# A decoder layer on eight cores: weights of output and context joined, causal strips zeroed by GpSimd, a new prologue

## The chip, the cores and the metric

The kernel runs as one program on the 8 NeuronCores of a Trainium2 chip. Each core has TensorE (PE in the rows), VectorE (DVE), ScalarE (ACT), GpSimd (POOL) and SyncE (SP), each working through its own instructions in order, with semaphores between them. The metric is the device time of one execution in microseconds (us), set by the slowest core; lower is better. The cores don't talk to each other.

## What is computed

One decoder layer in float32 on x of shape (2, 1024, 256), with a context of (2, 77, 256). Each of the three parts adds to x.

```
x = x + attn_block(layernorm(x))
#  attn_block: xn = ln(x)*g+b; q,k,v = xn @ qkv_w + qkv_b   (16 heads of 16)
#              a = softmax(causal(q k^T / 4)) v ; attn = a @ out_w + out_b ; x1 = x + attn
#              xs = ln(x1)*g1+b1 ; vs = 0
#              8 times: u = tanh(attn @ w_ctx + xs @ w_x + b_inl)
#                       vs = vs + 0.1*(u - xs - vs) ; xs = xs + 0.1*vs
#              x2 = x1 + xs ; x2 + gelu(ln(x2)*g2+b2 @ ff_w1 + ff_b1) @ ff_w2 + ff_b2
x = x + cross_attention(layernorm(x), ctx)      # 16 heads, 77 keys, biases bq, bk, bv, bo
x = x + tree_ffn(layernorm(x))                  # 8 trees of depth 7, hard routing, silu
```

The term `attn @ w_ctx` (the recurrence's context) is the same in all eight steps.

## The kernel before

**Sharing out.** Four cores share a batch row. A core owns every fourth token, 256 tokens in two tiles of 128 (`NT` = 2), and computes keys and values of all 1024 tokens (`x_nat`, `KEYS` = 8 tiles) itself. Features are two tiles of 128 (`KT` = 2). All engines' programs are written out by hand in one function, `layer`, and the order of the source is the order of execution.

**Prologue** (L286 to L300, L622 to L688, L928 to L1000). SyncE and ScalarE issue the loads: own_x, four pieces of `x_nat` of two tiles each, the three parts of `wqkv`, `vec` (all per-feature vectors). VectorE takes statistics (L637, L639) and normalises (L647), first own_x, then the key tiles. TensorE turns them (L939, L946), ScalarE scales them into `xn_t` (L465, L431), whose first 256 columns are the own tokens. Then TensorE multiplies queries (L988), and keys (`keys_of`, L961).

**Search of row maxima, with attention behind it.** A loop over 23 slots `j` on TensorE. In slots 0 to 15 `search_upper(j)` (L1012, two matmuls of 512 keys) and `search_lower(j)` (L1031) multiply head j's rounded queries and keys; VectorE adds the causal mask and takes the row maximum of each (L695 and L700), and the next head's upper search waits for that. The maxima of four heads are turned (L1040), kept by ScalarE (L489) and copied by a DMA (L491) into a row of the queries' operand `q2`. The same slots hold what is left of the keys (`keys_of(n, k)`), the values (`values_of`, L978), and from slot 6 on two attention steps `s` each: `scores(s)` (L1060), `hide(s)` (L1068: matmuls of the identity with a mask that add -1e30 to a strip of 32 queries per head), exp on ScalarE (L499), and one slot later `weigh` (L1081) with the values. Even steps have alternate banks of PSUM from step 22 on, odd steps one bank.

GpSimd meanwhile computes the low parts of queries and keys (L354, L361), places queries by head (L367), and then `base`, `ahead2`, `sel`, `wx_step` (L385 to L394), and late in attention `xk_apart` (L398). SyncE copies high and low parts into `q2` and `k2` behind it.

**After attention.** VectorE divides, adds the value bias, and turns into `o_t` (L716 to L740). TensorE multiplies by `out_w` in both orientations (L1137 by token, L1143 by feature); ScalarE keeps the second as `ctx_own` with its bias (L541), TensorE multiplies that by `w_ctx` (L1168, 16 matmul records), ScalarE keeps it (`c_sb`, L546). The norm of the sum becomes the first state (L764), and the recurrence starts (L1186). Then feed forward, cross attention (`cross_max`, `cross_norm`, L827 to L853), and the trees.

TensorE runs idle products of zeros (`keep_warm`, L929) where it would rest.

## Time and profile before

| | us |
|---|---|
| median of 3 runs | 177.0 (176.82 to 177.28) |
| the profiled execution | 176.75 |
| its slowest core (6), first to last instruction | 174.9 |
| its fastest core (2) | 172.0 |

Busy on core 6: TensorE 156.5 us (90%), VectorE 119.3 (68%), ScalarE 93.0 (53%), GpSimd 30.1 (17%). The chain of work that ended last goes through TensorE for 70% of the span and VectorE for 15%. Busy shares are averages over stages with different limits, so the stages are read one by one, each from the timeline of core 6. A row of the timeline has start, duration, engine, line of the source, operation, written and read names, shapes, count, and in brackets the idle time ahead of it and what ended that. A float32 matmul of the source is mostly two records.

### The profile page before, as it was taken

Reading aid. Unit: us, or ns where it says so; the run is one execution under the profiler, and the core shown is the slowest. Engines: PE = TensorE matmul, PEld = TensorE weight load, DVE = VectorE, ACT = ScalarE, POOL = GpSimd, SP = SyncE. Lnnn points to the kernel's source line nnn. Section 1 sums busy time; section 2 is a strip of 40 time slices with the busy share of each in tenths; the row PEclk is TensorE's granted clock in tenths of the full one; section 3 lists DMA queues with packets and bytes.
Section 4 is the critical chain, followed back from the end, with each engine's and each line's share of the span. In section 5 each row is a group of like instructions: output and inputs, shape, how many; then the busy total and the mean of one; then the engine's idle time right before and its main releaser. Section 6 shows DMA issues by size and latency. Waiting matters only on the chain.

```text
span 174.8 us, 3154 instructions; the slowest of 8 cores (172.0 to 174.9 us)
## 1 busy us (share of the span) xinstructions
PE 156.5 (90%) x1162; PEld 118.1 (68%) x1167; DVE 119.3 (68%) x285; ACT 93.0 (53%) x187; POOL 30.1 (17%) x41
## 2 busy tenths in 40 slices
PE   7729979999999769997999989999899969999994
PEld 2328535777677448655889965888466635999993
DVE  6886357786878880209477779996859976384772
ACT  2231584736455265772877775687424534375350
POOL 7520029999000000600000003000300000000000
PEclk9975999999999999999999999999999999999999
DMA  5856954856565500003999900000000000000001
GB/s 141 137 187 175 299 207 104 186 131 153 128 149 121 124 1 0 4 0 133 315 279 292 394 36 0 2 0 0 0 0 4 0 4 0 0 2 4 0 0 60
DMA packets 6158, 16.49 MB, mean 94 GB/s; under 512 B 1488, under 2 KB 2304, under 8 KB 5248
## 3 DMA queue, kind: packets, MB, share of 16 engines
q1 hardware_dynamic: 5328, 15.33, 32.3%
q10 hardware_dynamic: 784, 0.95, 1.6%
q8 instruction: 9, 0.15, 0.4%
q0 software_dynamic: 32, 0.02, 0.1%
q14 instruction: 5, 0.04, 0.1%
HBM read 11.26 MB, written 0.26 MB: 66 GB/s over the span
## 4 chain that ended last, share of the span: by engine, by line
PE 70%; DVE 15%; DMA 5%; ACT 4%; issue 2%; ACTq 2%
PE psum L1186 9%; PE psum L1060 6%; DMA wqkv<-in_wqkv 5%; PE psum L1012 5%; PE psum L922 5%; PE psum L1081 5%; PE psum L924 4%; PE psum L923 4%; PE psum L978 4%; PE psum L1206 4%; PE psum L1213 4%; PE psum L961 3%; PE psum L929 3%; PE psum L988 2%; DVE psum L695 2%
## 5 line engine op out<-in xcount | busy, mean ns | idle before, releaser
L695 DVE CUSTOM_DVE_ANT_0 psum<-psum,causal 128x1024 f32<-128x1024 f32 x16 | 19.9, 1243 | 4.7 <-PE psum L1012 4.7
L499 ACT ACTIVATE prob_wide<-psum 128x1024 f32<-128x1024 f32 (+3 forms) x16 | 13.8, 864 | 14.8 <-PE psum L1068 13.3
L929 PE MATMUL psum<-blank 128*128 128x512 bf16 x66 | 18.2, 409 | 1.5 <-DVE minus L632 1.2
L1186 PE MATMUL psum<-state,wx_step 128*128 128x128 f32 x128 | 16.7, 283 | 0.5 <-DVE state L780 0.3
L1186 PEld LDWEIGHTS psum<-state,wx_step 128*128 128x128 f32 x128 | 15.4, 191 | 1.7 <-DVE state L783 1.1
L1060 PE MATMUL psum<-q,k 97*128 97x512 f32 (+7 forms) x64 | 13.5, 326 | 1.8 <-ACT prob_wide L499 1.5
L1060 PEld LDWEIGHTS psum<-q,k 97*128 97x128 f32 x64 | 10.9, 189 | 5.9 <-ACT prob_wide L499 2.7
L700 DVE CUSTOM_DVE_ANT_0 psum<-psum,causal 128x512 f32<-128x512 f32 x16 | 11.5, 717 | 4.9 <-PE psum L1031 4.9
L419 ACT ACT_TABLE_LOAD x10 | 12.8, 1283 | 3.3 <-issue 3.1
L1012 PE MATMUL psum<-k_hi,q_apart 128*128 128x512 f32 x32 | 11.1, 427 | 2.9 <-DVE row_max L695 2.2
L929 PEld LDWEIGHTS psum<-blank 128*128 128x128 bf16 x71 | 7.1, 103 | 8.7 <-issue 2.6
L809 DVE TENSOR_TENSOR wt_lo<-wt,wt_hi 128x1024 fp32r<-128x1024 f32 x8 | 9.6, 1224 | 1.1 <-ACT wt_hi L576 1.0
L922 PE MATMUL psum<-wt_hi,masked_hi 128*128 128x256 f32 x32 | 9.6, 301 | 0.0
L909 DVE SCALAR_TENSOR_TENSOR masked<-psum,silu 128x512 f32<-128x512 f32 x8 | 5.5, 692 | 6.0 <-PE psum L1329 6.0
L922 PE MATMUL psum<-h_hi,wt_hi 128*128 128x256 f32 x32 | 9.2, 287 | 0.3 <-DVE h_lo L864 0.3
L1012 PEld LDWEIGHTS psum<-k_hi,q_apart 128*128 128x128 f32 x32 | 5.1, 188 | 6.4 <-issue 5.5
L613 ACT ACTIVATE masked_hi<-masked 128x512 fp32r<-128x512 f32 x8 | 5.1, 634 | 7.9 <-PE psum L924 6.6
L1081 PE MATMUL psum<-prob_wide,vq 128*32 128x256 f32 (+3 forms) x128 | 8.9, 351 | 0.1
L924 PE MATMUL psum<-h_hi,wt_lo 128*128 128x256 f32 x32 | 8.9, 278 | 0.0
L923 PE MATMUL psum<-h_lo,wt_hi 128*128 128x256 f32 x32 | 8.9, 278 | 0.0
L923 PE MATMUL psum<-wt_lo,masked_hi 128*128 128x256 f32 x32 | 8.9, 278 | 0.0
L924 PE MATMUL psum<-wt_hi,masked_lo 128*128 128x256 f32 x32 | 8.9, 278 | 0.0
(159 smaller groups left out, 362.1 us busy)
## 6 DMA issues: line engine op xcount, KB each, us to landing
wt<-in_wt SPq DMA_DIRECT2D x4, 1024.0 KB, 16.9
k<-k_hi SPq DMA_DIRECT2D x16, 128.0 KB
w<-in_w SPq DMA_DIRECT2D x2, 1024.0 KB, 8.1
wx<-in_wx SPq DMA_DIRECT2D x1, 1024.0 KB, 11.4
q<-q_hi SPq DMA_DIRECT2D x16, 64.0 KB
k<-k_lo SPq DMA_DIRECT2D x8, 128.0 KB
wo<-in_wo SPq DMA_DIRECT2D x1, 768.0 KB, 8.5
x_nat<-in_x_nat ACTq DMA_DIRECT2D x2, 256.0 KB, 7.1
```

Of the source, the lines that this page charges most:

```text
L419: act.activation(unused[:, column:column + 1], eps, function)
L499: act.activation(prob_of(s, q0), scores_of(s, q0), ACT.Exp, scale=SCALE).then_inc(prob_ready, 1)
L695: dve.tensor_tensor_reduce(scores, scores, causal[:], 1.0, LOW, ALU.add, ALU.max, accum_out=row_max[:, j // 4, j % 4, 1:2]).then_inc(upper ...
L700: dve.tensor_tensor_reduce(bank(lower_bank(j)), bank(lower_bank(j)), causal[:, HALF:SEQ], 1.0, LOW, ALU.add, ALU.max, accum_out=row_max[:, ...
L922: pe.matmul(out, rounded(w_hi), rounded(x_hi), start=start, stop=False, skip_group_check=True)
L923: pe.matmul(out, rounded(w_hi), rounded(x_lo), start=False, stop=False, skip_group_check=True)
L924: return pe.matmul(out, rounded(w_lo), rounded(x_hi), start=False, stop=stop, skip_group_check=True)
L929: pe.matmul(bank(at), blank[:, 0:P], blank[:], start=True, stop=True)
L1012: mm = pe.matmul(bank(6 + c), q_apart[:, m, j % HT, P:T], rounded(k_hi[:, m, c * HALF:(c + 1) * HALF]), start=True, stop=True)
L1060: pe.matmul(place[:, i], k2[0:97, 2 * qd + i, kt * P:(kt + 1) * P], q2[0:97, 2 * qd + i, :, q0:T], start=s % 2 == 0 or i == 0, stop=False, ...
L1081: mm = pe.matmul(psum[32 * h:32 * h + 32, 4, q0:T], vq[:, kt, 4 * qd + h], prob_of(s, q0)[:, h // 2, h % 2], start=s % KEYS == 0, stop=s % ...
L1186: mm = pe.matmul(bank(2 + t)[:, m * P:(m + 1) * P], wx_step[:, k, m * P:(m + 1) * P], state[:, n % 2, t, k], start=False, stop=m == KT - 1 ...
```

## The change

Six edits, all in `layer` and in the host's preparation of its inputs.

1. *Prologue.* The host puts each core's own tokens first within every four, so that the own tokens are every fourth column of the keys' `xn_t`. The own tokens' normalisation, transposes and scaling go; `own_x` is loaded later and only its statistics are taken. ScalarE normalises the pieces 0 and 2, VectorE 1 and 3. The query product is split in two, one half before search and one in slot 0.
2. *Slots.* Keys left over move from slots 0 to 3 to slots 1 to 4, values from slots 2 to 7 to slots 3 to 7. Odd steps alternate between two banks from step 22 on.
3. *Strips.* The mask is no longer added by TensorE. GpSimd multiplies the 32-column strips of each step's exp by 0 or 1, as 32-bit integers, and `weigh` waits for it (`prob_hidden`).
4. *Joint weights.* In slot 16 TensorE multiplies `out_w` by `w_ctx` (`wo_ctx`) and the bias `bo` by `w_ctx`. The recurrence's context is then `o_t` times `wo_ctx`, between the matmuls of the output product; `ctx_own` goes.
5. *Cross values.* `bv` is added once to the 77 values (VectorE) and not to each quotient. `xk_apart` moves from GpSimd to VectorE.
6. *Cross attention.* The fourth maximum goes ahead of the first norm, and the norms of the first 128 tokens become one.

```diff
-            sp.dma_start(own_x[:], a["own_x"]).then_inc(own_in, 16)
             sp.dma_start(x_nat[:, 0:2], ...)
             sp.dma_start(x_nat[:, 4:6], ...)
             sp.dma_start(wqkv[:, 1], a["wqkv"][:, 1]).then_inc(w_in[1], 16)
+            sp.dma_start(causal[:, HALF:SEQ], a["causal"]).then_inc(causal_in, 16)
+            sp.dma_start(own_x[:], a["own_x"]).then_inc(own_in, 16)
+            sp.dma_start(wqkv[:, 2], a["wqkv"][:, 2]).then_inc(w_in[2], 16)
             sp.wait_ge(xk_in[3], 16)
-            sp.dma_start(causal[:, HALF:SEQ], a["causal"]).then_inc(causal_in, 16)
-            sp.dma_start(wqkv[:, 2], a["wqkv"][:, 2]).then_inc(w_in[2], 16)
+            sp.wait_ge(w_in[0], 16)
...
+            def normal_keys(p):                                   # ScalarE
+                act.wait_ge(n1_rs, INVERTED[p] + 1)
+                for kt in (2 * p, 2 * p + 1):
+                    act.activation(x_nat[:, kt], x_nat[:, kt], ACT.Identity, bias=offset[:, kt:kt + 1],
+                                   scale=rs[:, NT + kt:NT + kt + 1]).then_inc(n1_done_act, 1)
...
+            def hide(s):                                          # GpSimd, behind wx_step
+                qd, kt, q0 = step_of(s)
+                pool.wait_ge(prob_ready, s + 1)
+                strips = prob_of(s, q0)[:, :, :, 0:STRIP].rearrange("p a e n -> p (a e) n").bitcast(I32)
+                pool.tensor_tensor(strips, strips, seen[:].to_broadcast([P, 4, STRIP]), ALU.mult).then_inc(prob_hidden, 1)
...
             def weigh(s):
-                pe.wait_ge(prob_ready, s + 1)
+                pe.wait_ge(prob_hidden, s + 1)
...
             high_keys(1)
             keep_queries(0, q_lo, q_whole)
+            keep_keys(0, k_lo, k_whole)
+            keep_keys(1, k_lo, k_whole)
+            act.wait_ge(q_ps, 2)
             keep_queries(1, rounded(q_hi), q_high)
             keep_queries(1, q_lo, q_whole)
-            keep_keys(0, k_lo, k_whole)
-            keep_keys(1, k_lo, k_whole)
...
-                if j < 4:
-                    keys_of(2 + j // 2, j % 2)
-                for i in {2: (0,), 3: (1,), 4: (2, 3), 5: (4, 5), 6: (6,), 7: (7,)}.get(j, ()):
+                if j == 0:
+                    queries_of(1)
+                elif j < 5:
+                    keys_of(2 + (j - 1) // 2, (j - 1) % 2)
+                for i in {3: (0,), 4: (1,), 5: (2, 3), 6: (4, 5), 7: (6, 7)}.get(j, ()):
                     values_of(i // 2, i % 2)
...
                 if j == HEADS:
-                    keep_warm(2, 5)
+                    joint_weights()
+                    joint_bias()
...
+            def context(k, t):
+                for m in range(KT):
+                    mm = pe.matmul(bank(2 + t)[:, m * P:(m + 1) * P], wo_ctx[:, k, m * P:(m + 1) * P],
+                                   o_t[:, k, t * P:(t + 1) * P], ...)
...
             cross_max(2)
-            cross_norm(0)
             cross_max(3)
-            cross_norm(1)
-            cross_norm(2)
+            cross_norm(0, 0, 0, 2)
+            cross_norm(1, 1, 0, 1)
+            cross_norm(2, 1, 1, 2)
             cross_res(0)
-            cross_norm(3)
             cross_res(1)
```

TensorE from the middle of slot 3 to slot 5, before (L961 keys, L978 values, L1031 lower search, L1012 upper search, L1040 the turned maxima):

```order
L961 MATMUL psum<-xn_t,wqkv 128x512
L978 MATMUL psum<-wqkv,xn_t 128x256 x2
L1031 MATMUL psum<-k_hi,q_apart 128x512
L1012 MATMUL psum<-k_hi,q_apart 128x512 x2
L978 MATMUL psum<-wqkv,xn_t 128x256 x4
L1040 MATMUL psum<-ident,row_max 8x128
L1031 MATMUL psum<-k_hi,q_apart 128x512
L1012 MATMUL psum<-k_hi,q_apart 128x512 x2
L978 MATMUL psum<-wqkv,xn_t 128x256 x4
```

The last key product (L961) stands in slot 3, and slots 4 and 5 hold two value blocks each. The same place after (L978 is now the keys, L997 the values, L1037 upper and L1056 lower search, L1065 the turned maxima):

```order
L978 MATMUL psum<-xn_t,wqkv 128x512
L997 MATMUL psum<-wqkv,xn_t 128x256 x2
L1056 MATMUL psum<-k_hi,q_apart 128x512
L1037 MATMUL psum<-k_hi,q_apart 128x512 x2
L978 MATMUL psum<-xn_t,wqkv 128x512
L997 MATMUL psum<-wqkv,xn_t 128x256 x2
L1065 MATMUL psum<-ident,row_max 8x128
L1056 MATMUL psum<-k_hi,q_apart 128x512
L1037 MATMUL psum<-k_hi,q_apart 128x512 x2
L997 MATMUL psum<-wqkv,xn_t 128x256 x4
```

The last key product has moved to slot 4, in front of the turned maxima, and a value block has moved back. GpSimd from `base` on, before:

```order
L385 TENSOR_SCALAR base<-own_x,mom,rs_own 128x256 x2
L389 TENSOR_TENSOR base<-base,rows 128x512
L390 TENSOR_TENSOR ahead<-own_x,rows 128x512
L392 CAST sel<-sel_f 128x256
L394 TENSOR_SCALAR wx_step<-wo 128x512
L398 TENSOR_SCALAR xk_apart<-xk,vec 128x2x77 x4
```

And after, up to the first strips (32 such rows in all):

```order
L393 TENSOR_TENSOR ahead<-own_x,rows 128x512
L395 CAST sel<-sel_f 128x256
L397 TENSOR_SCALAR wx_step<-wo 128x512
L406 TENSOR_TENSOR prob_wide<-prob_wide,seen 128x4x32
L406 TENSOR_TENSOR prob_late<-prob_late,seen 128x4x32
```

The strips stand behind the same list as before, and `xk_apart` is gone from it. TensorE from the output product to the recurrence, before:

```order
L1137 MATMUL psum<-wo,o_t 128x256 x2
L1143 MATMUL psum<-o_t,wo 128x256 x2
L1137 MATMUL psum<-wo,o_t 128x256 x2
L1143 MATMUL psum<-o_t,wo 128x256 x2
L1158 MATMUL psum<-ident,xh 128x128 x4
L1168 MATMUL psum<-ctx_own,wo 128x128 x8
L1186 MATMUL psum<-state,wx_step 128x128 x64
```

And after:

```order
L1173 MATMUL psum<-wo,o_t 128x256 x2
L1179 MATMUL psum<-o_t,wo_ctx 128x128 x4
L1173 MATMUL psum<-wo,o_t 128x256
L1179 MATMUL psum<-o_t,wo_ctx 128x128 x2
L1173 MATMUL psum<-wo,o_t 128x256
L1179 MATMUL psum<-o_t,wo_ctx 128x128 x2
L1197 MATMUL psum<-ident,xh 128x128 x4
L1214 MATMUL psum<-state,wx_step 128x128 x64
```

No product stands between the turned norm and the recurrence any more.

## Rows read from the trace of the kernel before

**Rows 1.** The cores: span and mean granted clock.

```profile
core 2: 172.0 us, clock 1.000
...
core 6: 174.9 us, clock 0.980
```

**Rows 2.** Timeline of core 6, prologue: start, duration, engine, line, operation, releaser.

```profile
11.80 0.33 SPq L291 DMA_DIRECT2D causal<-in_causal  x1
...
12.27 3.78 PE L988 MATMUL psum<-xn_t,wqkv 128*128 128x256 f32 x8 [3.58 <-DMA wqkv<-in_wqkv]
...
14.64 0.74 DVE L647 TENSOR_SCALAR x_nat<-x_nat,mom,rs 128x256 f32<-128x256 f32 x2
...
23.33 0.70 PE L1012 MATMUL psum<-k_hi,q_apart 128*128 128x512 f32 x2 [0.64 <-ACT k_hi L438]
```

**Rows 3.** Core 6 by stretches: busy time per engine, granted clock, DMA share, GB/s.

```profile
12.30:16.00 3.70, 3.70 (x9) 2.84 (x10) 2.94 (x11) 0.29 (x1) 0.00 (x0) 0.50 0.80 176
```

**Rows 4.** Timeline of core 6: the search.

```profile
24.06 1.23 DVE L695 CUSTOM_DVE_ANT_0 psum<-psum,causal 128x1024 f32<-128x1024 f32 x1 [0.39 <-PE psum L1012]
...
26.25 1.23 DVE L695 CUSTOM_DVE_ANT_0 psum<-psum,causal 128x1024 f32<-128x1024 f32 x1 [0.90 <-PE psum L1012]
...
43.41 0.73 PE L1012 MATMUL psum<-k_hi,q_apart 128*128 128x512 f32 x2
...
60.46 1.23 DVE L695 CUSTOM_DVE_ANT_0 psum<-psum,causal 128x1024 f32<-128x1024 f32 x1 [0.23 <-PE psum L1012]
```

**Rows 5.** The chain that ended last, core 6: start, duration, engine and line.

```profile
19.83 2.65 PE psum L961 x6
...
33.23 1.73 PE psum L978 x8
```

**Rows 6.** Timeline of core 6: GpSimd.

```profile
24.27 1.27 POOL L354 TENSOR_TENSOR q_lo<-q_lo,q_hi 128x512 f32<-128x512 f32 x1 [12.96 <-ACT q_lo L445]
...
31.75 2.56 POOL L361 TENSOR_TENSOR k_lo<-k_lo,k_hi 128x512 f32<-128x512 f32 x2
...
42.48 1.50 POOL L394 TENSOR_SCALAR wx_step<-wo 128x512 f32<-128x512 f32 x1
```

**Rows 7.** Timeline of core 6: copy of the maxima, first scores, first weighting.

```profile
35.40 1.20 ACTq L491 DMA_DIRECT2D q<-max_rows  x1
...
38.35 0.76 PEld L1060 LDWEIGHTS psum<-q,k 97*128 97x128 f32 x4 [0.59 <-issue]
...
42.78 0.16 PEld L1081 LDWEIGHTS psum<-prob_wide,vq 128*32 128x32 f32 x8 [0.35 <-ACT prob_wide L499]
```

**Rows 8.** GpSimd groups, forms apart: busy us, mean ns of one, idle before.

```profile
L385 POOL TENSOR_SCALAR base<-own_x,mom,rs_own 128x256 f32<-128x256 f32 x2 | 2.4, 1220 | 0.1
...
L407 POOL TENSOR_TENSOR ahead<-res,rows 128x256 f32<-128x256 f32 x2 | 1.4, 725 | 16.9 <-DVE xh L752 16.9
```

**Rows 9.** Timeline of core 6: after the search.

```profile
64.09 0.61 PE L929 MATMUL psum<-blank 128*128 128x512 bf16 x2
...
65.56 0.81 PE L1060 MATMUL psum<-q,k 97*128 97x384 f32 x4 [0.86 <-ACT prob_wide L499]
...
72.50 0.30 PEld L1060 LDWEIGHTS psum<-q,k 97*128 97x128 f32 x2 [0.38 <-ACT prob_late L499]
...
78.47 0.51 DVE L736 STREAM_TRANSPOSE parted<-psum 128x128 f32<-128x128 f32 x2 [4.38 <-PE psum L1081]
```

**Rows 10.** Timeline of core 6: from the norm to the recurrence.

```profile
83.99 1.37 DVE L764 TENSOR_SCALAR state<-psum,g_scaled,b_scaled 128x128 f32<-128x128 f32 x4
...
84.31 1.95 PE L1168 MATMUL psum<-ctx_own,wo 128*128 128x128 f32 x16
```

**Rows 11.** Timeline of core 6: the last statistics of cross attention.

```profile
144.83 0.18 DVE L746 BATCH_NORM_AGGREGATE mv<-st 128x2 f32<-128x6 f32 x1
```

**Rows 12.** Timeline of core 6: normalisation of own_x beside a memset of GpSimd.

```profile
4.17 1.83 POOL L336 MEMSET vq<- 128x2048 f32 x1
...
5.40 1.44 DVE L647 TENSOR_SCALAR xn<-own_x,mom,rs 128x256 f32<-128x256 f32 x2
```

367 lines of the change are left out of this document (189 added, 178 removed).

## The prediction, made before the changed kernel had run

> **What bounds the kernel now.** I read the list of cores first, then the chain that ended last, then the timeline around each place that the edit touches. Core 6 sets the time: a span of 174.9 us at a mean clock of 0.98, where core 2 took 172.0 at 1.00 [rows 1]. The clock is lost in the prologue: core 6 runs its query product at half of it (0.50, which is 1.2 GHz) after TensorE had stood idle for 3.6 us for the query weights [rows 2, 3], and the first upper search matmul starts at 23.33 [rows 2].
>
> From there on the stages have different limits. The search for the row maxima is a ring between TensorE and VectorE: the step from one head's upper maximum to the next is 2.19 us where nothing else is in the way (24.06 to 26.25), and 2.43 on average over fifteen heads (24.06 to 60.46) [rows 4]. The excess comes from heads whose slot TensorE fills with key and value products. The steps of attention (exp, then weighting) share those slots and continue to 78.47, where VectorE turns the last sums [rows 9]. Then comes a latency chain up to the first recurrence matmul at 86.26 [rows 10], the recurrence, the feed forward, the cross attention (a VectorE chain that ends with the statistics that end at 145.0 [rows 11]) and the tree stage, which TensorE fills. I call the start of the first upper search matmul S; a time "S+n" is relative to it.
>
> **The prologue.** Before, the core's own 256 tokens go through statistics, normalisation, transposition and scaling first, and the query product waits for its weights (12.27) ahead of all key work: the last key tile is normalised at 15.38, the last key products run from 19.66, S is 23.33 [rows 2]. After, tokens are permuted so that the own ones are every fourth column of the keys' tile: the separate path goes (4 transposes, 2 scalings, 2 normalisations), ScalarE normalises half of the tiles, and one query half follows the first key product. The last x piece lands at 11.8 at the latest (SyncE's next issue there waited for it [rows 2]); it is now issued ahead of vec. I take 11.2. Statistics 1.1, root, reciprocal and offset 0.5, two tiles on ScalarE 1.0: 13.8. Eight transposes 0.9, scaling 0.8, a query half 0.86, two key products 0.86 each (a product is two of the records that take 0.43 apiece; six are issued in 2.65 [rows 5]), rounding 0.7, with some overlap: S = 18.8 at 2.4 GHz. At 1.2 GHz for the matmuls among them S is 21.8, since TensorE still has gaps ahead of the last transposes. The spread of 2.9 between cores 2 and 6 [rows 1] has the same size and the same cause. For the slowest core I take 20.5: a gain of **2.8**, bounds 1.0 and 4.6.
>
> **The search up to the first weighting.** The second query half takes the key product's place in slot 0, so all key products come one slot later, and so do the values, now two blocks each in slots 6 and 7 (one before). A key product is 0.86, a value block 0.86 (eight value records, two blocks, are 1.73 [rows 5]). Slots 0 and 1 have room; slot 2 loses its value block and falls to 2.19. Slots 6 and 7 grow to 3.1 and 3.6, so the first weighting is due at S+20.1, where before it came at 42.78, S+19.45 [rows 7]. That is +0.6.
>
> The larger item is what the weighting waits for. The strips of the causal mask were added by TensorE ahead of exp; now GpSimd multiplies them after exp, and weighting waits for that. GpSimd works through a list in order, and it is a full one: it began at 24.27 and finished the scaled recurrence weights at 43.98, S+20.65, with one wait of a microsecond [rows 6]. The strips stand behind that. The list's last key subtraction was ready at S+9.7 (33.03 minus 23.33). After, the fourth key block is multiplied in slot 4 rather than slot 3: slot 4 starts near S+9.0, with search and product the block is there at S+10.3, rounded and copied by S+11.75. So that subtraction ends at S+13.0, and the 9.67 us behind it (34.31 to 43.98, all unchanged) end at **S+22.7**. A strip step has 128 elements per partition: two-input GpSimd rows are 0.72 for 256 and 1.28 for 512 elements, a slope of 0.55 per 256, which extrapolates to 0.45; bounds 0.28 (the slope alone) and 1.22 (the dearest row of 256 elements) [rows 6, 8]. The two first strips are done at S+23.7, their weighting at S+24.2. Before, slot 8 began at 43.41, S+20.1 [rows 4]. Cost: **+4.1** (3.5 to 5.6).
>
> Part of this stall falls earlier: the row of maxima is copied by a DMA that ScalarE issues in 1.20 us and that had landed within 2.95 of its issue (35.40 to 38.35) [rows 7]. Since ScalarE finishes the fourth key block two microseconds later, that copy starts near S+13.5, and the first scores wait until S+15.3 to S+16.5 where they were due at S+14.4. That is inside the 4.1, not on top.
>
> From slot 8 to 15 the strip matmuls' removal counts, three small ones per slot of which some 0.15 us lay on the ring. Most slots fall towards 2.19; over slots 8 to 15 I sum 15.7 for 16.3: **-0.5**. GpSimd needs 0.9 per slot there, and hides.
>
> **The slots after the search.** Slot 16 takes the joint weights (four products of 256 columns, 1.73) and the joint bias (four of one column, eight weight loads, 0.9) for two warming matmuls. TensorE had warming and waiting from 64.09 to 65.56 there [rows 9], so 2.6 replaces 1.5: +1.1. After that odd steps have a second bank, which ends a wait of 0.38 per slot for the odd exp [rows 9], and the exp of an even step starts before the odd step's scores, so that ScalarE becomes the limit. Going through slots 17 to 22, the last exp ends at 76.9 for 77.9, the last strip costs 0.55 with its two handovers: **-0.5** (-1.2 to +0.6). ScalarE's copy of the cross values and GpSimd's four masked keys go to VectorE, which waits there for the next sums and has the room for some 2 us.
>
> **After attention.** The chain had turned norm, then context times w_ctx (16 records, 84.31 to 86.26), then recurrence [rows 10]. The context now comes from o_t in the gaps of the output product; the first recurrence matmul waits for the first state (VectorE, the first two of four operations from 83.99, so 84.7 [rows 10]) and for the kept context (ScalarE 83.9): **-1.5** (-1.2 to -1.7).
>
> **Cross attention.** Four additions of the value bias go, the fourth maximum no longer stands behind a norm (it can start 1.0 earlier, when its scores are there), and two norms become one. Walking the chain through, the last statistics end at 143.4 for 145.0 [rows 11]: **-1.6** (-1.0 to -2.0).
>
> **Sum.** -2.8 + 4.1 - 0.5 - 0.5 - 1.5 - 1.6 = -2.8 on the profiled execution: span 172.1. The profiled run took 176.75 for a span of 174.9, so 1.85 lies around it: 174.0. Its 176.75 is 0.25 under the median of 177.0, less than the terms are sure to.
>
> **Where a rule of the notes meets the rows.** VectorE's normalisation of own_x took 1.44 for two beside GpSimd's memset, where two take 0.74 when GpSimd rests [rows 2, 12]. The Trainium skill (GPSIMD Engine Reference, section 8, Key points) says that GpSimd shares its SBUF interfaces with VectorE and collides with instructions in a two-port mode or with two SBUF inputs; the trace agrees (1.44 against 0.74). The search's own VectorE operation reads PSUM and one SBUF tensor, so by this rule it does not collide; if it did, strips would double to 0.9, the first two would cost 0.9 more, and the sum would give 174.9.
>
> **Rivals.**
> (B) GpSimd doesn't bind: its list turns out short enough, or ScalarE delivers the fourth block earlier. For it: the list is 19.7 us only with unchanged neighbours. Then of the 4.1 only 0.6 stays: 170.5.
> (C) The prologue gives little: 1.0 in place of 2.8, because the pieces land late or all matmuls run at 1.2 GHz. 175.8.
> (D) The gap of 1 to 3 us that the stall opens on TensorE in slots 6 and 7 drops its clock, as the gap of 3.6 did at 12 us [rows 2, 3]. The price is the 2.9 between core 6 and core 2 [rows 1]: 176.9.
> (E) Slower than before: the strips' 32-bit integer product is dear on GpSimd. At c us each the steps can't end before S+22.8+32c. With S 2.8 earlier and 3.1 saved behind, the kernel gets slower when that passes S+55.1+5.9, at c = 1.18 (S+55.1 is 78.4 now). The base row, 256 elements at 1.22 [rows 8], gives 22.8 + 39.0 + 0.5 = S+62.3, 7.2 later than S+55.1: 7.2 - 2.8 - 3.1 = +1.3, 178.1. Against it: that row has two per-partition operands and twice the elements.
>
> **How the numbers follow.** Forecast (A) 0.50, its own range 172.5 to 175.5; B 0.17; C 0.17; D 0.08; E 0.08. The range from 170.0 to 177.2 leaves out E and the tails. A measurement of this kernel tells 0.3%, about 0.5 us, from no change. Faster by more than that: A, B, nearly all of C and a share of D, 0.83; within it 0.07; slower 0.10.
>
> **What would show it.** The first upper search matmul of the slowest core between 18.8 and 21.8. The first weighting record about 23.3 us behind it, with GpSimd's strip as its releaser, and GpSimd busy from S+1 to S+22.7 without a longer wait than the one for k_lo. Strips near 0.45. First recurrence matmul about 1.5 nearer to the end of weighting, last statistics 1.6 nearer to the start of cross scores. The forecast is wrong if strips wait for nothing else than exp in slot 7 (B), or if one takes over 0.7.

## The result, and the profile after

The changed kernel takes 181.1 us (median; 179.3 in the profiled execution) against 176.9 for the kernel before: ratio 1.0211, 95% interval 1.0163 to 1.0258. Measured again on another chip (run e9_after, below) the ratio is 1.0131, interval 1.0057 to 1.0204. It is slower, by one to two and a half per cent, where 174.0 and a gain had been forecast. The ratios leave out executions that took over 1.5% more than the fastest of their kernel (here 182.2, of 179.3, 180.9, 181.3 and 182.2) or in which one die ran at a lower clock than the other, as in the profiled one of e1_lists below, though only from 114 us on.

The profiled execution is the fastest of the four. In the two others that count, the slowest core took 179.1 and 179.5 at a mean clock of 0.952, for 177.5 and 0.971 here: more time at the lower clock, in stages that no trace shows.

The list of cores comes first again. Its columns are span and mean granted clock:

```profile
core 0: 173.2 us, clock 0.990
core 1: 177.5 us, clock 0.971
...
core 5: 173.4 us, clock 1.000
...
core 7: 177.5 us, clock 0.971
```

The span goes with the clock. Core 5, the only one at full clock throughout, needs 173.4; core 2 before, also at full clock, needed 172.0 [rows 1]. So two losses have to be found: 1.4 us between these two, and some 4 us of clock on the slowest where the kernel before lost 2.9. The page of core 7 shows in its clock line where the second one lies: in the prologue, as before, and in slice 21 of 40, near 90 us, which is new.

```profile
PEclk9975999999999999999969999999999999999999
```

To read stage by stage I take seven marks from the timelines: the first upper search matmul (S), that of slot 8, that of slot 15, the last weighting (the start of its last row, called the end of weighting), the first and the last recurrence matmul, and the first tree product. Differences after minus before, in us, once between the two slowest cores and once between the two cores at full clock:

| Stage | Forecast | Core 6 to core 7 | Full clock, core 2 to core 5 |
|---|---|---|---|
| start to S | -2.8 | +1.22 | +1.29 |
| S to slot 8 | +4.1 | +4.05 | +4.05 |
| slot 8 to slot 15 | -0.5 | -0.59 | -0.58 |
| to the end of weighting | -0.5 | -0.28 | -0.32 |
| to the first recurrence matmul | -1.5 | -1.34 | -1.35 |
| recurrence | 0 | +1.28 | -0.01 |
| to the first tree product | -1.6 | -1.91 | -1.93 |
| tree stage | 0 | +0.19 | +0.27 |
| sum | -2.8 | +2.62 | +1.42 |

Five terms came within about 0.3 us, and these five cancel, as forecast: 4.05 lost up to slot 8, 4.1 gained behind it. What decides is the other two. The prologue missed by 4.0, and the recurrence held a loss that the sum did not have.

The two pairs are single cores, and the prologue differs from core to core: S lies between 20.28 and 23.33 before and between 20.15 and 24.55 after, and its median over the eight cores is 21.83 in both. So the prologue lost 1.2 between the slowest cores, and nothing on the median one.

**The prologue.** Timeline of core 7, VectorE: start, duration, engine, line, operation, and in brackets the idle time ahead with what ended it.

```profile
4.56 0.43 DVE L650 BATCH_NORM_STATS2 stats<-x_nat 128x6 f32<-128x256 f32 x1 [1.20 <-DMA x_nat<-in_x_nat]
...
9.48 0.43 DVE L650 BATCH_NORM_STATS2 stats<-x_nat 128x6 f32<-128x256 f32 x1 [3.75 <-DMA x_nat<-in_x_nat]
...
12.72 0.42 DVE L650 BATCH_NORM_STATS2 stats<-x_nat 128x6 f32<-128x256 f32 x1
...
16.06 0.17 DVE L662 RECIPROCAL rs<-sd 128x2 f32<-128x2 f32 x1 [1.94 <-ACT sd L436]
16.26 0.73 DVE L671 TENSOR_SCALAR x_nat<-x_nat,mom,rs 128x256 f32<-128x256 f32 x2
```

The last piece of x was not what VectorE waited for. It waited 3.75 for the second, and from there its statistics ran on without a gap, the last piece's at 12.72, where the kernel before had them at 12.53 (core 6):

```profile
12.53 0.42 DVE L637 BATCH_NORM_STATS2 stats<-x_nat 128x6 f32<-128x256 f32 x1
```

The time that the own tokens' statistics had filled became idle. Then 1.94 went on a root that ScalarE took behind a scaling, which itself had waited for TensorE's transposes. TensorE, same core:

```profile
12.17 1.09 PE L963 MATMUL psum<-ident,x_nat 128*128 128x128 f32 x4 [5.39 <-ACT x_nat L443]
...
15.99 2.05 PE L978 MATMUL psum<-xn_t,wqkv 128*128 128x512 f32 x2 [0.17 <-ACT xn_t L449]
17.82 1.12 PE L963 MATMUL psum<-ident,x_nat 128*128 128x128 f32 x8
18.78 1.02 PE L978 MATMUL psum<-xn_t,wqkv 128*128 128x512 f32 x2
19.94 2.02 PE L1009 MATMUL psum<-xn_t,wqkv 128*128 128x256 f32 x4
21.78 1.90 PE L978 MATMUL psum<-xn_t,wqkv 128*128 128x512 f32 x4
...
24.55 0.70 PE L1037 MATMUL psum<-k_hi,q_apart 128*128 128x512 f32 x2 [0.54 <-ACT k_hi L456]
```

TensorE was idle for 5.39 us and then ran at half clock (two key records in 2.05, later two in 1.02). And at full clock four query records of 256 columns (L1009) took 2.02, more than four key records of twice the columns (1.90).

The other cores tell the same by their differences (times in us from the span's start):

| Core | Second piece's statistics | Last piece's statistics | End of normalising | TensorE at half clock ahead of S | S |
|---|---|---|---|---|---|
| 6 | 6.79 | 10.53 | 13.40 | no | 20.15 |
| 0 | 5.83 | 10.87 | 13.70 | yes | 21.61 |
| 5 | 8.60 | 11.83 | 14.82 | no | 21.57 |
| 7 | 9.48 | 12.72 | 17.01 | yes, longer | 24.55 |

On cores 6 and 0, where the second piece came early, VectorE did wait for the last piece, as the prediction had it for every core:

```profile
10.53 0.43 DVE L650 BATCH_NORM_STATS2 stats<-x_nat 128x6 f32<-128x256 f32 x1 [0.42 <-DMA x_nat<-in_x_nat]
```

On the other six, the last piece's statistics start 3.2 us behind the second's. Before, normalising ended between 14.76 and 15.50 on all eight cores, though the second piece landed anywhere between 5.9 and 8.8; after, it ends between 13.40 and 17.01. The own tokens' work had evened out the landings.

**The stall at the first weighting.** Timeline of core 7, GpSimd and TensorE:

```profile
36.52 1.27 POOL L364 TENSOR_TENSOR k_lo<-k_lo,k_hi 128x512 f32<-128x512 f32 x1 [3.31 <-ACT k_lo L456]
...
45.96 1.50 POOL L397 TENSOR_SCALAR wx_step<-wo 128x512 f32<-128x512 f32 x1
47.55 0.45 POOL L406 TENSOR_TENSOR prob_wide<-prob_wide,seen 128x128 int32<-128x128 int32 x1
```

```profile
40.53 0.88 PE L1088 MATMUL psum<-q,k 97*128 97x512 f32 x4 [1.32 <-DMA q<-max_rows]
...
48.05 0.64 PE L1100 MATMUL psum<-prob_wide,vq 128*32 128x256 f32 x8 [1.56 <-POOL prob_wide L406]
...
48.68 0.73 PE L1037 MATMUL psum<-k_hi,q_apart 128*128 128x512 f32 x2
```

With S = 24.55 the list ends at S+22.9 (forecast S+22.7), the first weighting starts at S+23.5 with the strip as its releaser, and slot 8 starts at S+24.1. A strip takes 0.45. The first scores wait for the row of maxima until S+16.0.

**Around the recurrence.** Core 7, then core 5, by stretches: busy times of PE, PEld, DVE, ACT, POOL, then the granted clock, DMA share and GB/s.

```profile
84.00:89.00 5.00, 3.39 (x23) 2.62 (x22) 4.61 (x17) 2.37 (x7) 0.00 (x0) 1.00 0.65 228
89.00:93.00 4.00, 3.75 (x19) 3.78 (x20) 1.64 (x5) 2.08 (x7) 0.00 (x0) 0.58 0.96 293
```

```profile
89.00:93.00 4.00, 3.96 (x32) 3.63 (x31) 3.21 (x8) 2.86 (x9) 0.00 (x0) 1.00 0.97 291
```

On core 7 the granted clock falls to 1.2 GHz just after the recurrence begins, and 19 matmuls fit where core 5 has 32. Five of the eight cores (1, 2, 3, 6, 7) have such a stretch; their recurrence lasts 18.4 to 18.7 us, the others' 17.1. No core of the kernel before had one. Ahead of it TensorE is idle (timeline, core 7, then core 6 of the kernel before):

```profile
85.91 0.61 PE L1179 MATMUL psum<-o_t,wo_ctx 128*128 128x128 f32 x4
87.94 0.96 PE L1197 MATMUL psum<-ident,xh 128*128 128x128 f32 x4 [1.43 <-DVE xh L778]
89.25 2.10 PE L1214 MATMUL psum<-state,wx_step 128*128 128x128 f32 x10 [0.35 <-issue]
```

```profile
83.51 0.96 PE L1158 MATMUL psum<-ident,xh 128*128 128x128 f32 x4 [1.06 <-DVE xh L752]
```

The last statistics of the cross attention end at 147.43 in the profile of core 7, 14.08 behind the first cross maximum; before, that distance was 15.99 on core 2.

```profile
147.25 0.18 DVE L772 BATCH_NORM_AGGREGATE mv<-st 128x2 f32<-128x6 f32 x1
```

### The profile page after: what moved, and what is told of

The parts are those of the page before. It is cut to its first block, busy times and chain, and to the rows that moved or that the text cites. A ratio compares the mean times of both kernels' runs of the same rounds, so it can differ in the third digit from the quotient of the medians.

```text
span 177.5 us, 3097 instructions; the slowest of 8 cores (173.2 to 177.5 us)
## 1 busy us (share of the span) xinstructions
PE 157.3 (89%) x1125; PEld 117.2 (66%) x1125; DVE 117.6 (66%) x280; ACT 92.7 (52%) x185; POOL 41.8 (24%) x68
## 4 chain that ended last, share of the span: by engine, by line
PE 62%; POOL 11%; DVE 11%; issue 5%; DMA 5%; ACT 5%; ACTq 1%; POOLq 0%; DVEq 0%
PE psum L1214 10%; DMA x_nat<-in_x_nat 5%; PE psum L946 5%; PE psum L1100 5%; PE psum L1088 4%; PE psum L948 4%; PE psum L947 4%; PE psum L1234 4%; PE psum L1241 4%; PE psum L953 3%; POOL k_lo L364 3%; PE psum L1037 3%; PE psum L978 3%; PE psum L1291 2%; POOL q_apart L370 2%
## 5 line engine op out<-in xcount | busy, mean ns | idle before, releaser
L709 DVE CUSTOM_DVE_ANT_0 psum<-psum,causal 128x1024 f32<-128x1024 f32 x16 | 19.9, 1241 | 6.1 <-PE psum L1037 6.1
L953 PE MATMUL psum<-blank 128*128 128x512 bf16 x73 | 20.7, 419 | 1.2 <-DVE minus L645 1.2
L515 ACT ACTIVATE prob_wide<-psum 128x1024 f32<-128x1024 f32 (+3 forms) x16 | 13.8, 864 | 12.6 <-PE psum L1088 11.0
L1214 PE MATMUL psum<-state,wx_step 128*128 128x128 f32 x128 | 18.0, 299 | 0.8 <-issue 0.3
L1214 PEld LDWEIGHTS psum<-state,wx_step 128*128 128x128 f32 x128 | 16.7, 209 | 2.1 <-DVE state L809 1.3
L1088 PE MATMUL psum<-q,k 97*128 97x512 f32 (+7 forms) x64 | 12.7, 321 | 1.9 <-DMA q<-max_rows 1.3
L953 PEld LDWEIGHTS psum<-blank 128*128 128x128 bf16 x73 | 7.6, 106 | 9.0 <-issue 2.8
L1037 PE MATMUL psum<-k_hi,q_apart 128*128 128x512 f32 x32 | 11.1, 427 | 2.7 <-DVE row_max L709 2.0
L406 POOL TENSOR_TENSOR prob_wide<-prob_wide,seen 128x128 int32<-128x128 int32 x16 | 7.4, 464 | 20.5 <-ACT prob_wide L515 20.4
L1037 PEld LDWEIGHTS psum<-k_hi,q_apart 128*128 128x128 f32 x32 | 5.2, 189 | 6.1 <-issue 4.6
L978 PE MATMUL psum<-xn_t,wqkv 128*128 128x512 f32 x16 | 9.1, 660 | 0.2 <-ACT xn_t L449 0.2
```

Of the source, the lines that this page charges most:

```text
L515: act.activation(prob_of(s, q0), scores_of(s, q0), ACT.Exp, scale=SCALE).then_inc(prob_ready, 1)
L709: dve.tensor_tensor_reduce(scores, scores, causal[:], 1.0, LOW, ALU.add, ALU.max, accum_out=row_max[:, j // 4, j % 4, 1:2]).then_inc(upper ...
L953: pe.matmul(bank(at), blank[:, 0:P], blank[:], start=True, stop=True)
L978: mm = pe.matmul(bank(KEY_BANK[i]), wqkv[:, 1, k, m * P:(m + 1) * P], xn_t[:, k, c * HALF:(c + 1) * HALF], start=k == 0, stop=k == KT - 1)
L1037: mm = pe.matmul(bank(6 + c), q_apart[:, m, j % HT, P:T], rounded(k_hi[:, m, c * HALF:(c + 1) * HALF]), start=True, stop=True)
L1088: mm = pe.matmul(place[:, i], k2[0:97, 2 * qd + i, kt * P:(kt + 1) * P], q2[0:97, 2 * qd + i, :, q0:T], start=s % 2 == 0 or i == 0, stop=s ...
```

## The experiments

The theory after this reading: four causes, each in its own place. GpSimd's list and the late fourth key block hold the first weighting; the second piece of x and the stepped read hold the prologue; a gap that used to be filled drops the clock at the recurrence. The rivals are in the expectations. Stage lengths are quoted from the profiled execution. Behind S they repeat to a few hundredths from core to core wherever the clock doesn't fall, so a stage tells more than the total.

### e1_lists: GpSimd's list behind the strips

```diff
-            pool.wait_ge(own_rs, 1)
-            for t in range(NT):
-                pool.tensor_scalar(base[:, t], ...)
...
-            pool.tensor_scalar(wx_step[:], wo[:, 3], DT * DT, None, ALU.mult).then_inc(wx_scaled, 1)
...
+            spare = {3: lambda: own_base(0), 5: lambda: own_base(1), 7: base_row, 9: ahead_row, 11: round_sel, 13: scale_wx}
             for s in range(STEPS):
                 hide(s)
+                if s in spare:
+                    spare[s]()
```

> The kernel after, with the six GpSimd operations that no strip needs (two scalings of own_x, the two row additions, the copy of sel, the scaling of the recurrence weights) moved behind strips 3, 5, 7, 9, 11 and 13. Theory (GpSimd's list holds the first weighting): the last key subtraction ends near S+13 and the part copies near S+16, so the first weighting starts at S+19.8 to S+20.4 instead of S+23.5, and the span falls by 3.1 to 3.6 us on every core. Rival (the stacked operands and the row of maxima are late too, since ScalarE finishes the fourth key block later): the first scores stay at S+16, the first weighting comes no earlier than S+22, and the gain is under 1.5 us.

Ratio 0.9999 (0.9941 to 1.0057). The first weighting comes at S+21.9 on the median core, 1.6 earlier, half of what the theory wanted; the first scores stay at S+16.0. GpSimd now waits for exp rather than the other way round (timeline, core 1, where S is 24.43):

```profile
36.41 1.27 POOL L364 TENSOR_TENSOR k_lo<-k_lo,k_hi 128x512 f32<-128x512 f32 x1 [3.32 <-ACT k_lo L467]
37.74 2.61 POOL L370 CAST q_apart<-q_hi 32x512 fp32r<-32x512 f32 x4
42.37 0.46 POOL L392 TENSOR_TENSOR prob_wide<-prob_wide,seen 128x128 int32<-128x128 int32 x1 [2.01 <-ACT prob_late L526]
```

The list bound, and 1.6 of the 4.1 is what moving it alone gives back. Behind it stood something nearly as late: the rival's wait, though the weighting came 0.1 ahead of the rival's bound. ScalarE on the same core:

```profile
35.06 0.69 ACT L467 ACTIVATE k_hi<-psum,vec 128x512 fp32r<-128x512 f32 x1 [3.32 <-PE psum L989]
...
36.35 1.28 ACT L441 ACT_TABLE_LOAD   x1
...
37.75 0.25 ACT L516 ACTIVATE max_rows<-psum 8x128 fp32r<-8x128 f32 x1
38.03 1.08 ACTq L518 DMA_DIRECT2D q<-max_rows  x1
```

ScalarE waits 3.32 for the fourth key block; the table load, the maxima and their DMA stand behind it.

### e6_lists_keys: the key products a slot earlier as well

```diff
-                elif j < 5:
-                    keys_of(2 + (j - 1) // 2, (j - 1) % 2)
-                for i in {3: (0,), 4: (1,), 5: (2, 3), 6: (4, 5), 7: (6, 7)}.get(j, ()):
+                for i in {1: (4, 5), 2: (6,), 3: (7,)}.get(j, ()):
+                    keys_of(i // 2, i % 2)
+                for i in {3: (0,), 4: (1, 2), 5: (3, 4), 6: (5,), 7: (6, 7)}.get(j, ()):
                     values_of(i // 2, i % 2)
```

> e1_lists (GpSimd's six idle-time operations behind the strips) and, besides, the last two key products moved up: two parts in slot 1, one each in slots 2 and 3, the value blocks to slots 3 to 7 as 1, 2, 2, 1, 2. Theory (in e1_lists the first weighting still came at S+21.9 because the fourth key block was rounded late, at S+11 to S+12.5, and ScalarE's table load, the row of maxima and its DMA stood behind it, so the first scores waited until S+16.0): the fourth block is rounded by S+9.5, the first scores start by S+14.5 to S+15 and the first weighting at S+19.5 to S+20.4, 1.5 to 2.4 us ahead of e1_lists. Rival (the two value blocks per slot set it): first scores move, but the first weighting stays at S+21.5 or later.

Ratio 0.9924 (0.9892 to 0.9956): with the stall gone the kernel is 0.8% faster than the one before. First scores at S+15.0, first weighting at S+20.0. Timeline of core 7, S = 24.10:

```profile
39.06 0.78 PE L1099 MATMUL psum<-q,k 97*128 97x512 f32 x4
...
44.10 0.64 PE L1111 MATMUL psum<-prob_wide,vq 128*32 128x256 f32 x8
```

Neither row has a bracket, so TensorE waits for nothing there. Of the 4.05 us of stall the list accounts for 1.6 and, once it is moved, the place of the last key block for 1.9; the key products were not moved alone. 0.5 is left (S+20.0 against S+19.45), close to the 0.6 that the prediction had for fuller slots; no run takes that part away.

### e2_warm: warming in the gap ahead of the recurrence

```diff
             context(1, 1)
+            keep_warm(3, 6)
...
                 turn_norm(n2, t, 5 - t)
+            keep_warm(1, 6)
             pe.wait_ge(wx_scaled, 1)
```

> The kernel after, with three warming matmuls behind the last context product and one behind the turned norm. Theory (the clock falls at the start of the recurrence because of TensorE's idle 1.4 us there, which the removed by-feature and context products used to shorten): no core shows a stretch at 1.2 GHz between 80 and 95 us, the recurrence lasts 17.1 us on all cores (18.4 on core 7 before the edit), and the slowest core gains about 1.3 us where it had the stretch; a core that had none stays within 0.2. Rival (the fall comes from something else, such as the stall in slots 6 and 7): five of eight cores still show it, and the time stays within 0.3 us.

Ratio 1.0040 (1.0017 to 1.0063). No core has the stretch, and the recurrence takes 17.1 to 17.2 on all eight; every other stage is unchanged. Timeline of core 3:

```profile
85.83 0.81 PE L953 MATMUL psum<-blank 128*128 128x512 bf16 x3
87.42 0.96 PE L1198 MATMUL psum<-ident,xh 128*128 128x128 f32 x4 [0.78 <-DVE xh L778]
88.21 0.38 PE L953 MATMUL psum<-blank 128*128 128x512 bf16 x1
88.73 1.46 PE L1216 MATMUL psum<-state,wx_step 128*128 128x128 f32 x11
```

Counted over the profiled executions of all kernels that keep the gap open (e9_after, e1, e3, e4, e5, e6, e7, e10 and the kernel after), 31 of 72 cores have the stretch; with warming in it (e2, e8, e12) none of 24. So the idle 1.4 us lets the clock fall, and whether it does is a draw per core. If the draws are independent, at least one of eight cores pays in 99 of 100 executions (an estimate: 1 - (41/72)^8); the time grows by it when that core is also late in S.

### e3_dma: fewer copies behind x

```diff
-            sp.dma_start(causal[:, HALF:SEQ], a["causal"]).then_inc(causal_in, 16)
-            sp.dma_start(own_x[:], a["own_x"]).then_inc(own_in, 16)
-            sp.dma_start(wqkv[:, 2], a["wqkv"][:, 2]).then_inc(w_in[2], 16)
             sp.wait_ge(xk_in[3], 16)
+            sp.dma_start(own_x[:], a["own_x"]).then_inc(own_in, 16)
+            sp.dma_start(causal[:, HALF:SEQ], a["causal"]).then_inc(causal_in, 16)
+            sp.dma_start(wqkv[:, 2], a["wqkv"][:, 2]).then_inc(w_in[2], 16)
```

> The kernel after, with the copies of own_x, the causal mask and the value weights issued once the last piece of x has landed, so that 768 KB fewer compete with x. Theory (the pieces of x land late because everything is issued at once): the second piece lands before 8.0 us (8.6 to 9.5 in the kernel after), the last near 10, and S comes 1.3 to 2.0 us earlier. Rival (the landings depend on the issue order of x and of the weights alone): S stays within 0.3 us of 21.6 to 24.6.

The theory fell. The second piece's statistics start between 6.6 and 9.5 us (5.8 to 9.5 in the kernel after, where the expectation quotes 8.6 as the least) and S lies between 19.5 and 23.7 on the eight cores, median 22.7. The last piece landed at 9.1 to 10.9, median 10.2 for 10.4. What is issued behind x doesn't hold the second piece up. There is no ratio for this kernel.

### e5_x_first: x ahead of the weights

```diff
             sp.dma_start(x_nat[:, 4:6], a["x_nat"][:, 4:6]).then_inc(xk_in[2], 16)
+            sp.wait_ge(xk_in[1], 16)
             sp.dma_start(wqkv[:, 1], a["wqkv"][:, 1]).then_inc(w_in[1], 16)
+            sp.dma_start(wqkv[:, 0], a["wqkv"][:, 0]).then_inc(w_in[0], 16)
...
-            act.dma_start(ident[:], a["ident"]).then_inc(ident_in, 16)
             act.dma_start(x_nat[:, 2:4], a["x_nat"][:, 2:4]).then_inc(xk_in[1], 16)
             act.dma_start(x_nat[:, 6:8], a["x_nat"][:, 6:8]).then_inc(xk_in[3], 16)
+            act.dma_start(ident[:], a["ident"]).then_inc(ident_in, 16)
             act.dma_start(vec[:], a["vec"]).then_inc(vec_in, 16)
-            act.dma_start(wqkv[:, 0], a["wqkv"][:, 0]).then_inc(w_in[0], 16)
```

> The kernel after, with the four pieces of x first in both queues, and the key and query weights issued by SyncE only when the second piece has landed. Theory (the second piece lands late, at 8.1 to 9.5 us on seven of eight cores, because x, both weights and the small inputs are all in flight together, and VectorE's 4.4 us of statistics behind it set the prologue): the second piece lands by 6.5, TensorE's first transposes start near 8.5 to 9, and S comes at 18.8 to 19.5 on a core at full clock (21.57 on core 5 of the kernel after), 2 to 2.5 us off the span. Rival (a landing takes this long whatever else is in flight): the second piece still lands after 8, S stays at 21 to 24, and the weights, now issued later, cost up to 1 us more.

Ratio 0.9938 (0.9895 to 0.9981). VectorE on core 5:

```profile
3.87 0.43 DVE L651 BATCH_NORM_STATS2 stats<-x_nat 128x6 f32<-128x256 f32 x1 [0.52 <-DMA x_nat<-in_x_nat]
...
4.96 0.39 DVE L651 BATCH_NORM_STATS2 stats<-x_nat 128x6 f32<-128x256 f32 x1
...
8.16 0.42 DVE L651 BATCH_NORM_STATS2 stats<-x_nat 128x6 f32<-128x256 f32 x1
```

The second piece is worked on at 4.96 right behind the first (5.0 to 7.3 on the eight cores, nowhere with a wait; in the kernel after it was later than 8.1 on six cores, not on seven as the expectation says), and the last at 8.16. S comes at 18.0 to 20.8, median 19.5 for 21.8. TensorE's idle time ahead of the first transposes shrinks with it, 1.10 here, and only one core still has its clock halved in the prologue, for five. It was what shared the DMA engines with the pieces of x that held them: the same bytes, in another order. The edit moves three things at once, the identity matrix from ahead of ScalarE's pieces (the second piece is issued 0.44 us earlier by it), the key weights from beside the last piece, and the query weights; which of them counts is open. The Trainium skill (DMA: Bandwidth & Descriptors, "Issuing engines are not separate DMA queues") says that copies started by different engines run on the same DMA engines and interleave. The trace agrees: in the kernel after, SyncE's key weights and ScalarE's last piece of x, issued 0.02 us apart, landed within 0.2 to 0.5 us of each other on every core (9.7 to 10.8 and 10.0 to 11.1); with the weights held back in e5, the last piece landed at 6.2 to 8.5.

### e4_contiguous and e7_own_first: the step of the query read

```diff
-                    mm = pe.matmul(bank(1 - m)[:, 0:T], wqkv[:, 0, k, m * P:(m + 1) * P], xn_t[:, k, 0:SEQ:SHARE],
+                    mm = pe.matmul(bank(1 - m)[:, 0:T], wqkv[:, 0, k, m * P:(m + 1) * P], xn_t[:, k, 0:T],
```

> The kernel after, with the query products reading the first 256 columns of the keys' tile instead of every fourth column, so the queries are those of other tokens; the work is the same size. Theory (a moving operand of 4-byte elements read with a stride of 16 bytes runs at half the rate: the four records of a query half took 2.02 us on a core at 2.4 GHz, where my sum had 0.86): the half takes 0.9 to 1.2 us, S comes 0.9 earlier, slot 0 gets 0.9 shorter where the second half stands in it, which hides or not: 0.9 to 1.8 us in all. Rival (the half is slow for another cause, its waits or weight loads): still 2.0 us and S unchanged.

This kernel computes the queries of other tokens; the work is the same. The four records start 0.29, 0.21 and 0.22 us apart (0.49, 0.45, 0.45 in the kernel after), and from the first of them to S it is 3.69 on core 5, for 4.60. Ratio 1.0056 (1.0004 to 1.0107). From S to the first scores nothing changes: in slot 0 the second half lay beside VectorE. The same with the right tokens:

```diff
-        token = (SHARE * np.arange(SEQ // SHARE)[:, None] + inside).reshape(-1)
+        token = (P * np.arange(SEQ // P)[:, None, None] + SHARE * np.arange(STRIP)[None, None] + inside[None, :, None]).reshape(-1)
...
-                                   xn_t[:, k, 0:SEQ:SHARE],
+                                   xn_t[:, k].rearrange("p (t c) -> p t c", c=P)[:, :, 0:STRIP],
```

> The kernel after, with the tokens of each block of 128 in another order: the core's own 32 first, then the others, so that the query products read eight runs of 32 neighbouring columns instead of every fourth column. Theory (the step of 16 bytes costs, as e4_contiguous showed: 0.29, 0.21, 0.22 us apart instead of 0.45 to 0.49): the four records of a half take 0.9 to 1.0 us instead of 2.02, S comes 0.9 us nearer to the fourth key record, and the span falls by about 0.9. Rival (only one unbroken run is fast): 2.0 us as before, nothing gained.

Timeline of core 0 of e7_own_first, then core 5 of the kernel after, both at full clock:

```profile
15.18 1.10 PE L1009 MATMUL psum<-xn_t,wqkv 128*128 128x256 f32 x4
16.12 1.88 PE L978 MATMUL psum<-xn_t,wqkv 128*128 128x512 f32 x4
```

```profile
16.97 2.02 PE L1009 MATMUL psum<-xn_t,wqkv 128*128 128x256 f32 x4
18.81 1.90 PE L978 MATMUL psum<-xn_t,wqkv 128*128 128x512 f32 x4
```

Eight runs of 32 columns are as fast as one of 256. From the first of the four records to S it is 3.69 again, on every core. The step of 16 bytes alone costs the factor of two, and 0.91 us ahead of S. There is no ratio for this kernel. The Trainium skill (SBUF — State Buffer, "Door 1: The DMA port swizzle") describes lines of 16 bytes in SBUF and full bandwidth only with two or more hits in a line; with one 4-byte element in each line the query read is such a case, and the trace agrees: 0.45 us from record to record instead of 0.21. The same section of the Trainium skill calls a stride of up to 4 fp32 elements free. That is this step, and the measurement decides: it costs a factor of two.

### e9_after: the kernel after once more

> The kernel after once more, unchanged, on the same chip as the three kernels beside it. Theory (each gap of TensorE is a chance for its clock to fall, and the kernel has three such places, in the prologue, in slots 6 and 7, and ahead of the recurrence): cores with a stretch at 1.2 GHz near 84 to 92 us, four or more of eight; a core without any at 173.4; the stages as before, S+23.5 for the first weighting; a ratio of 1.01 to 1.025. Rival (the first measurement was a chance draw of slow starts): a ratio within 0.5% of 1.

Ratio 1.0131 (1.0057 to 1.0204), so the loss is real; its size differs from the first measurement's, and so does the clock. In the profiled execution only core 7 has the stretch at the recurrence, not four or more; the core without any needed 172.2. All stages repeat (S+23.5, then 15.7, 18.0, 6.9, 42.5).

### e10_bias_back and e11_context_behind: two of the gains undone

```diff
                 dve.wait_ge(xo_divided, i1)
+                for m in range(m0, m1):
+                    out = divided[:, m, t * P:(t + 1) * P]
+                    dve.tensor_tensor(out, out, base[:, 0, 0:P], ALU.add).then_inc(xo_shifted, 1)
+                dve.wait_ge(xo_shifted, i1)
                 dve.transpose(o_t[:, m0:m1, t * P:(t + 1) * P], ...)
```

> The kernel after, with an addition of 128 elements per row put back behind each of the four divisions of the cross attention (it adds other numbers than the value bias, so the output is not the reference's; the work is that of the kernel before). Theory (each addition took 0.29 with a step of 0.32 to the next on VectorE's chain, four on the path): the stretch from the end of the recurrence to the first tree product gets 1.0 to 1.3 us longer, 43.5 to 43.8 where the kernel after had 42.5. The rest of the 1.9 gained there belongs to the joined divisions and to the fourth maximum going ahead of the first division. Rival (the additions lie beside other work): under 0.3.

Ratio 1.0184 (1.0082 to 1.0287). This kernel adds numbers that are not the bias. The stage from the recurrence to the tree takes 43.50 on the median core for 42.48: the additions were worth 1.02 of the 1.91, and 0.89 is left for the joined division and the maximum that goes first, which no run tells apart.

```diff
             attention_out(0, 1)
-            context(0, 0)
-            context(0, 1)
             attention_out(1, 0)
-            context(1, 0)
             attention_out(1, 1)
-            context(1, 1)
-            keep_warm(3, 6)
+            keep_warm(6, 6)
...
                 turn_norm(n2, t, 5 - t)
-            keep_warm(1, 6)
+            for t in range(NT):
+                for k in range(KT):
+                    context(k, t)
```

The lines are set against e2_warm. ScalarE also takes both roots ahead of keeping the contexts.

> e2_warm with the 16 context products moved from the gaps of the output product to behind the turned norms, where the kernel before had its own; the warming there is six products long. Theory (the gain after attention is the 1.95 us of those products that now lie beside VectorE's norm, less what the recurrence waits for anyway): from the end of weighting to the first recurrence product 8.1 to 8.9 us, where e2_warm has 6.88 and the kernel before 8.22. Rival (the gain came from the removed by-feature output product alone): 7.3 or less.

Ratio 1.0148 (1.0070 to 1.0226). From the end of weighting to the recurrence 8.10 for 6.88: 1.22 of the 1.34 gained there is the place of the context products. And the recurrence got 0.99 longer, 18.12 on all cores, with no fall of the clock: ScalarE's table load now lay in its first step (timeline, core 7).

```profile
89.67 0.63 ACT L553 ACTIVATE c_sb<-psum,c_bias 128x128 f32<-128x128 f32 x2 [0.27 <-PE psum L1179]
90.31 1.28 ACT L430 ACT_TABLE_LOAD   x1
```

### e8_all and e12_all_warmer: everything together

e8_all has the edits of e6, e5, e7 and e2; e12_all_warmer besides:

```diff
-            keep_warm(18, 5)
+            keep_warm(21, 5)
```

> All of it together: GpSimd's list and key products as in e6_lists_keys, x first as in e5_x_first, own tokens first as in e7_own_first, and the warming matmuls of e2_warm. If the terms add up: S near 18 to 19 on a core at full clock, the first weighting near S+20, no stretch at 1.2 GHz near 88 us, and a span of 173.4 - 3.5 - 2.3 - 0.9 = 166.7 us there; the slowest core near 169, and so a time near 171, 3% under the kernel before. If they don't add up (the search or ScalarE binds in the slots instead), the span stays above 169 on a core at full clock.

> e8_all with 21 warming matmuls at the start instead of 18, so that they last until about 7.9 us rather than 6.6. Theory (core 1 of e8_all had a stretch at 1.2 GHz behind an idle time of 3.6 us ahead of the first transposes, and it alone set the time, at 168.6 against 165.6 to 167.5): no core, or one, has such a stretch, slowest core 167.0 to 168.0, the time 0 to 1 us under e8_all. Rival (the spread comes from the landing of x, not from the clock): the same 170.5 within 0.5.

e8_all: 170.5 us, ratio 0.9650 (0.9599 to 0.9700). e12_all_warmer: 170.2 us, ratio 0.9638 (0.9562 to 0.9714). S is 18.8 and 18.9 on the median core, the first weighting S+19.9, the recurrence 17.1 on all cores. The gains add up: from the median core of the kernel after, 3.0 in S (2.3 in e5 and 0.9 in e7 by themselves) and 3.6 in the stall (3.5 in e6). Cores of e12_all_warmer:

```profile
core 0: 165.8 us, clock 1.000
core 1: 167.6 us, clock 1.000
...
core 4: 167.6 us, clock 1.000
...
core 7: 165.7 us, clock 1.000
```

No core loses clock ahead of the end, and the spread of 1.9 that is left stands in S already (17.5 to 19.6). No core has core 1's stretch any more (168.6 in e8_all), but the difference between the two kernels is far inside their intervals, and in two of e12's four executions the slowest core took 169.0 and 169.4 at full clock, above the 167.0 to 168.0 expected. That speaks for the rival, the landing of x; it is not settled.

## Why the prediction was wrong

- **Prologue, forecast -2.8, measured +1.2 between the slowest cores: the step that failed.** "The last x piece lands at 11.8 at the latest" and "I take 11.2", then the statistics of that piece at once. The landing was right (11.07 on core 7). The step that was wrong is that VectorE is free then. The limit was the second piece, at 9.48 on core 7, and VectorE's own work behind it: 3.24 until it reached the last piece (12.72 for the 11.2 that I took). From there normalising ended at 16.99 where I had 13.8: 4.3 for the 2.6 of the sum. Core 5, at full clock, took 3.0 for it, and core 7 waited for the root behind transposes at half clock. (The last piece is normalised by VectorE in 0.73, not by ScalarE in 1.0 as the sum says; that cost nothing.) Before, the own tokens, issued first, had filled the wait. The removed work was cover for a DMA, and I booked it as a gain. Of the 4.0 missed, 3.2 lie up to the end of normalising. e5 gives 2.3 of S back on the median core by moving the landings alone.
- **"A query half 0.86"** was the second failed size: 2.02 a half, because I priced a stepped read by the row of an unbroken one (e4, e7; 0.91 of it on the path).
- **The clock in the prologue.** I had put the slowest core midway between 18.8 and 21.8. TensorE's idle time on the slowest core rose to 5.39 (3.58 before), and it ran the transposes and the first key product at half clock. With the landings and the step mended (e8_all), S came out at 18.8 on the median core, the full-clock value of the sum. That agreement is luck: normalising ends at 13.0 there, for 13.8, and S follows 5.8 later, for 5.0.
- **S to slot 8, +4.1 against +4.05**, list end S+22.7 against S+22.9, strips 0.45 as extrapolated. The place and the size were right. Its parts were less clear-cut than the text had them: it named GpSimd's list as the wait and put the late scores "inside the 4.1, not on top". e1 and e6 show two waits behind one cause, the late fourth key block: through GpSimd's list, and through ScalarE's rounding with the table load and the row of maxima behind it. So mending the list alone gives 1.6.
- **Slots 8 to 15** -0.6 for -0.5, **slots 16 to 22** -0.3 for -0.5, **after attention** -1.3 for -1.5, **cross attention** -1.9 for -1.6: right in size. e10 and e11 show the mechanism of the last two for the parts that they undo (1.0 and 1.2); no run takes the first two apart.
- **Recurrence, forecast 0, measured +1.3 on core 7.** The sum counts the context and by-feature products that go only for the time that they had taken, and puts nothing for the recurrence. Their removal widened TensorE's idle time ahead of the turned norm from 1.06 to 1.43 us and took the 1.95 us of products behind it away, and the clock fell behind it on 31 of 72 cores, and on none with warming there (e2). Which of the two changes opens the way is not told apart. Rival D had the mechanism and placed it in slots 6 and 7; there it did occur, on one core of eight (core 3, 1.0 us over slots 8 to 15), at a third of the price that it had.
- **Rivals.** B was refuted: the strip was the releaser. C was too kind, since the prologue lost. E was refuted, with strips at 464 ns. By the rule on shared SBUF interfaces (the Trainium skill, GPSIMD Engine Reference, section 8) the search's operation doesn't collide, and it didn't: 1241 ns with the strips beside it, 1243 before.
- **The range** of 170.0 to 177.2 failed because its upper end came from C and D alone. No case in it let the prologue lose, and none let the clock fall in the recurrence; the forecast gain of 2.8 was the prologue's alone, as the other terms cancel.

## What to carry to other kernels

Before booking removed work as a gain, ask what it covered: here own statistics had hidden a DMA landing, and two small products had kept TensorE's clock up. Where an engine's list is one wait and another engine's rounding the next, moving one pays only up to the other. And lay out operands that TensorE reads so that neighbouring columns lie side by side; a host permutation that gathers the own tokens in runs adds nothing on the chip, while every fourth element cost a factor of two.

## What the runs showed of the hardware

- A matmul's moving operand of 4-byte elements at a step of 16 bytes: 0.45 us per record of 256 columns at full clock; unbroken, or in runs of 32: 0.21 to 0.22.
- A gap of 1.4 us of TensorE ahead of the recurrence was followed by half clock on 31 of 72 cores, and by none of 24 with warming in it; the cost was 1.0 to 1.6 us each time.
- Of copies issued together in the first 2 us, the second piece of x was worked on 2 us earlier (medians 6.4 and 8.4) when the weights were issued once the second piece was there and the identity behind x; holding back 768 KB issued behind them brought it no earlier.
- A GpSimd product of 128 32-bit integers per partition with a broadcast operand took 0.46 us on average on the slowest core (0.45 to 0.58), while VectorE's search operation beside it took 1.24 as before.
